# First chunk of a fused FFN, attention, FFN kernel: the low-rank factors behind the x tiles, statistics by pairs of tiles, and another order of the first two weight tiles

## What was changed

The low-rank factors (`lora_p`, `lora_j[0]`) are no longer loaded from ScalarE's queue beside the x tiles, but from SyncE's queue behind them. VectorE takes statistics and the power -1/2 for tiles 0 and 1 first and then for tiles 2 and 3, and normalizes all four tiles itself; ScalarE's share in that and the `shift` vector are gone. TensorE's 60 transposes of the identity become 41, and the 8 behind the transposes of x are gone. On all engines the work of weight tiles 0 and 1 is written out in a new order, with deltas 3, 4 and 5 ahead of the first product, and the gate products of tile 0 in two parts, those with the high part of x first. From weight tile 2 on, nothing is changed.

```diff
-WARM, KEPT_WARM = 60, 8
+WARM = 41
@@ SyncE
             for t in range(CT):
                 sp.dma_start(xres[:, t, :], x_tiles[:, t, :]).then_inc(s_x[t], 16)
-
+            sp.dma_start(LPraw[:], lora_p).then_inc(s_lp_in, 16)
+            sp.dma_start(WF[slot(0)][0:LROWS, 4, 0:LT_WIDTH], lora_j[0]).then_inc(s_lora[0], 16)
@@ GpSimd
                 pool.wait_ge(s_ident, 2)
+                some_rstd(0, 1, 0, 2)
+                pool.wait_ge(s_rstd[0], 1)
                 pool.wait_ge(s_lphi, 1)
                 c = slice(0, D)
                 nc.gpsimd.tensor_tensor(LP[A_LOW, c], LPraw[A_LOW, c], LP[A_LOW, c].bitcast(F32),
                                         ALU.subtract).then_inc(s_lpa, 1)
                 pool.wait_ge(s_lpa, 1)
-                some_rstd(0, 1, 0, CT)
+                some_rstd(0, 2, 2, 2)
+                pool.wait_ge(s_rstd[0], 2)
@@ TensorE
+                if 5 <= d < 9:
+                    pe.wait_ge(s_xlo[0], d - 4)
...
+            def first_products(i, w, x, ks):
+                for k in ks:
+                    mm = pe.matmul(bank[i][:], W[slot(0)][:, 2 * i + w, k * P:(k + 1) * P], XT[:, x, k, :],
+                                   start=((k, w, x) == (0, 0, 0)), stop=((k, x) == (KD - 1, 1)))
+                return mm
+            def first_gate_high():
+                pe.wait_ge(s_xhi[0], CT)
+                pe.wait_ge(s_full, 2)
+                for half in range(2):
+                    pe.wait_ge(s_whi, half + 1)
+                    first_products(0, 0, 0, range(2 * half, 2 * half + 2))
+                for half in range(2):
+                    pe.wait_ge(s_wlo0, half + 1)
+                    first_products(0, 1, 0, range(2 * half, 2 * half + 2))
+            def first_gate_low():
+                pe.wait_ge(s_xlo[0], CT)
+                first_products(0, 0, 1, range(KD)).then_inc(s_gate[0], 1)
+            def first_up():
+                pe.wait_ge(s_full, 3)
+                for w, x in ((0, 0), (1, 0), (0, 1)):
+                    mm = first_products(1, w, x, range(KD))
+                mm.then_inc(s_up[0], 1)
...
-                for d in range(3):
+                turn_x(0, 0, 0)
+                turn_x(0, 0, 1)
+                delta(0)
+                delta(1)
+                turn_x(0, 0, 2)
+                delta(2)
+                turn_x(0, 0, 3)
+                for d in (3, 4, 5):
                     delta(d)
-                for t in range(CT):
-                    turn_x(0, 0, t)
-                for n in range(KEPT_WARM):
-                    pe.matmul(bank[2][:, 0:P], ident[:], ident[:], start=True, stop=True, is_transpose=True)
-                for j in range(HT):
+                first_gate_high()
+                for d in (6, 7, 8):
+                    delta(d)
+                first_gate_low()
+                first_up()
+                delta(9)
+                gate_up(0, 0, 1)
+                down(0, 0, 0)
+                delta(10)
+                for j in range(2, HT):
@@ ScalarE
-                act.dma_start(LPraw[:], lora_p).then_inc(s_lp_in, 16)
-                act.dma_start(WF[slot(0)][0:LROWS, 4, 0:LT_WIDTH], lora_j[0]).then_inc(s_lora[0], 16)
...
                 lora_hi(0)
-                for t in (CT - 2, CT - 1):
-                    act.wait_ge(s_shift, 1)
-                    nc.scalar.activation(XN[:, t, :], xres[:, t, :], ACT.Identity, bias=shift[:, t:t + 1],
-                                         scale=rstd[:, t:t + 1]).then_inc(s_xna, 1)
+                lora_hi(1)
                 input_hi(0, 0, 0)
+                weight_hi(0)
                 input_hi(0, 0, 1)
-                weight_hi(0)
                 input_hi(0, 0, 2)
+                weight_hi(1)
                 input_hi(0, 0, 3)
-                weight_hi(1)
-                lora_hi(1)
+                lora_hi(2)
                 weight_hi(2)
-                lora_hi(2)
...
@@ VectorE
-                for t in range(CT):
-                    dve.wait_ge(s_x[t], 16)
-                    tile_stats(t)
-                some_stats(0, 0, CT)
+                dve.wait_ge(s_x[0], 16)
+                tile_stats(0)
+                dve.wait_ge(s_x[1], 16)
+                tile_stats(1)
+                some_stats(0, 0, 2)
+                dve.wait_ge(s_x[2], 16)
+                tile_stats(2)
+                dve.wait_ge(s_x[3], 16)
+                tile_stats(3)
+                normalized_tile(0, 1, 0)
+                normalized_tile(0, 1, 1)
+                some_stats(0, 2, 2)
+                lora_lo(0)
                 dve.wait_ge(s_lphi, 1)
                 c = slice(D, 2 * D)
                 nc.vector.tensor_tensor(LP[A_LOW, c], LPraw[A_LOW, c], LP[A_LOW, c].bitcast(F32),
                                         ALU.subtract).then_inc(s_lplo, 1)
-                lora_lo(0)
-                dve.wait_ge(s_rstd[0], 1)
-                nc.vector.scalar_tensor_tensor(shift[:], mv[:, 0:CT, 0], -1.0, rstd[:, 0:CT], ALU.mult,
-                                               ALU.mult).then_inc(s_shift, 1)
-                for t in range(CT // 2):
-                    normalized_tile(0, 1, t)
                 weight_full(0)
+                normalized_tile(0, 2, 2)
+                normalized_tile(0, 2, 3)
+                weight_full(1)
+                lora_lo(1)
                 input_lo(0, 0, 0)
                 input_lo(0, 0, 1)
-                weight_full(1)
                 input_lo(0, 0, 2)
+                lora_lo(2)
                 input_lo(0, 0, 3)
                 weight_full(2)
...
```

More of the change, by code:

```diff
@@ L135, in prog @@
         rstd = sb("rstd", [P, TT])
-        shift = sb("shift", [P, CT])
         mask = sb("mask", [P, SEQ])
@@ L222, in prog @@
         s_lphi = sem("s_lphi")
-        s_shift = sem("s_shift")
-        s_xna = sem("s_xna")
         s_lplo = sem("s_lplo")
@@ L313, in deltas_after @@
         def deltas_after(j):
-            if j == 0:
-                return (3, 4), (5, 6, 7), ()
             return [[d for d in (3 * j + 5 + i,) if d < 3 * HT] for i in range(3)]
@@ L508, in first_chunk @@
                                             part(W[slot(0)], i, 0).bitcast(F32), ALU.subtract).then_inc(s_wlo0, 1)
-                second_half(0, 2)
+                second_half(0, 3)
             def rms(t):
@@ L608, in turn_x @@
             def turn_x(n, c, t):
[L610 to L613, removed]
+                pe.wait_ge(s_xn[n], c * CT + t + 1)
                 for k in range(KD):
@@ L650, in gate_or_up @@
                     pe.wait_ge(s_wl[j], 16)
[L651 to L657, removed]
+                if n == 0 and c == 0:
                     pe.wait_ge(s_wlo, 3 * (j - 1) + i + 1)
@@ L661, in gate_or_up @@
                     pe.wait_ge((s_silu, s_mul)[i][n], m)
[L662 to L667, removed]
-                for k, w, x in order:
[L669 to L676, removed]
+                order = [(k, w, x) for k in range(KD) for w, x in ((0, 0), (0, 1), (1, 0))]
@@ L677, in gate_or_up @@
+                for k, w, x in order:
+                    if n == 0 and c == 0 and i == 0 and (k, w, x) == (2, 0, 0):
                         pe.wait_ge(s_wlo, 3 * (j - 1) + 2)
-                    mm = pe.matmul(b[:], W[slot(j, n)][:, 2 * i + w, k * P:(k + 1) * P], XT[:, x, k, :],
+                    mm = pe.matmul(bank[i][:], W[slot(j, n)][:, 2 * i + w, k * P:(k + 1) * P], XT[:, x, k, :],
                                    start=((k, w, x) == order[0]), stop=((k, w, x) == order[-1]))
                 mm.then_inc((s_gate, s_up)[i][n], 1)
+            def first_products(i, w, x, ks):
[3 more added lines that the diff above has]
+                return mm
@@ L799, in first_chunk @@
                         turn_next(0, 0, 1)
-                    if j >= 1:
-                        down(0, 0, j - 1)
+                    down(0, 0, j - 1)
                     for d in third:
@@ L1168, in first_chunk @@
                 lora_hi(0)
-                for t in (CT - 2, CT - 1):
-                    act.wait_ge(s_shift, 1)
-                    nc.scalar.activation(XN[:, t, :], xres[:, t, :], ACT.Identity, bias=shift[:, t:t + 1],
-                                         scale=rstd[:, t:t + 1]).then_inc(s_xna, 1)
+                lora_hi(1)
                 input_hi(0, 0, 0)
+                weight_hi(0)
                 input_hi(0, 0, 1)
-                weight_hi(0)
                 input_hi(0, 0, 2)
+                weight_hi(1)
                 input_hi(0, 0, 3)
-                weight_hi(1)
-                lora_hi(1)
+                lora_hi(2)
                 weight_hi(2)
-                lora_hi(2)
-                for j in range(HT):
+                weight_hi(3)
+                lora_hi(3)
+                weight_hi(4)
+                silu(0, 0, 0)
+                lora_hi(4)
+                weight_hi(5)
+                silu(0, 0, 1)
+                for d in range(6, 11):
+                    weight_hi(d)
+                for j in range(2, HT):
```

(44 more changed lines are left out.)

## The program it belongs to

```python
x = x + 0.5 * ffn(layernorm(x), gate_w, up_w, down_w, gate_a, gate_b, up_a, up_b, down_a, down_b)
x = x + attention(layernorm(x), ...)          # 32 heads, low-rank queries and keys, causal
x = x + 0.5 * ffn(layernorm(x), ...)          # the same weights again

def matmul_lora(x, w, a, b):
    out = einsum('bsd,hd->bsh', x, w)
    return out + einsum('bsr,hr->bsh', einsum('bsd,rd->bsr', x, a), b)

def ffn(x, ...):
    gate = matmul_lora(x, gate_w, gate_a, gate_b)
    up = matmul_lora(x, up_w, up_a, up_b)
    return matmul_lora(silu(gate) * up, down_w, down_a, down_b)
```

## Baseline

| what | before |
|---|---|
| time, median of 3 (lowest to highest) | 890.26 us (890.13 to 891.53) |
| the profiled execution's own time | 891.28 us |
| its span in the profile | 889.5 us |
| TensorE matmul busy | 876.2 us, 98% of the span |
| VectorE, ScalarE, GpSimd busy | 549.3, 473.8, 238.5 us |
| mean granted TensorE clock | 0.995 |
| share of TensorE in the chain that ended last | 91% |

### Its profile

How to read it: one execution, slowest core, us unless ns; L and a number is a source line. 1 busy time by engine, 2 the same in 40 slices (tenths; PEclk the granted TensorE clock), 3 DMA queues, 4 the chain that set the end, 5 groups by cost and what they waited for, 6 DMA issues and landing times.

```text
span 889.5 us, 13305 instructions
## 1 busy us (share of the span) xinstructions
PE 876.2 (98%) x4747; PEld 706.7 (79%) x4747; DVE 549.3 (62%) x1463; ACT 473.8 (53%) x1188; POOL 238.5 (27%) x286
## 2 busy tenths in 40 slices
PE   8999999999998999999999999999999999999998
PEld 8788888888876878787878777787877788888886
DVE  7877463444788677777777777777776721232222
ACT  4333223335698778788788888887876200010000
POOL 3003022140325443534344434434340130000000
PEclk9999999999999899999999999999999999999999
DMA  9985311100201011101110111000015910000001
GB/s 312 353 347 213 142 31 51 57 1 0 75 12 64 21 49 48 43 6 49 48 48 1 48 49 49 13 36 27 28 68 226 427 61 1 0 35 14 1 1 47
DMA packets 17938, 69.00 MB, mean 78 GB/s; under 512 B 2128, under 2 KB 4336, under 8 KB 15056
## 3 DMA queue, kind: packets, MB, share of 16 engines
q1 hardware_dynamic: 17360, 67.08, 20.3%
q10 hardware_dynamic: 512, 1.07, 0.4%
HBM read 48.74 MB, written 19.40 MB: 77 GB/s over the span
## 4 chain that ended last, share of the span: by engine, by line
PE 91%; DVE 4%; ACT 3%; issue 1%; DMA 1%; POOL 0%; SPq 0%; ACTq 0%; POOLq 0%
PE bank L678 27%; PE bank L691 13%; PE bank L911 13%; PE bank L983 9%; PE bank L956 7%; PE bank L935 7%; PE bank L866 2%; PE bank L867 2%; PE bank L868 2%; PE bank L846 2%; PE bank L869 2%; PE bank L870 2%; PE bank L835 1%; PE bank L745 1%; DVE stat L1460 1%; DVE PR L1715 1%
## 5 line engine op out<-in xcount | busy, mean ns | idle before, releaser
L678 PE MATMUL bank<-XT,W 128*128 128x512 f32 x1056 | 251.1, 391 | 1.1 <-ACT XT L1132 0.8
L678 PEld LDWEIGHTS bank<-XT,W 128*128 128x128 f32 x1056 | 196.5, 188 | 42.5 <-issue 1.0
L1288 ACT ACTIVATE PR<-PR,low 128x512 f32<-128x512 f32 (+3 forms) x256 | 142.5, 558 | 54.9 <-DVE low L1704 54.4
L560 POOL TENSOR_TENSOR QF<-QF,SB 64x512 f32<-64x512 f32 x64 | 82.1, 1282 | 238.7 <-DVE SB L1688 236.2
L1158 ACT ACTIVATE S<-bank 128x512 f32<-128x512 f32 x44 | 26.3, 598 | 194.3 <-PE bank L678 194.3
L1704 DVE CUSTOM_DVE_ANT_0 PR<-bank,mask 128x512 f32<-128x512 f32 (+3 forms) x256 | 116.1, 485 | 21.6 <-PE bank L911 18.9
L1529 DVE TENSOR_TENSOR H<-bank,S 128x512 f32<-128x512 f32 x44 | 30.3, 689 | 150.2 <-PE bank L678 150.0
L691 PE MATMUL bank<-W,HH 128*128 128x512 f32 x352 | 109.6, 392 | 1.4 <-issue 1.4
L935 PE MATMUL bank<-ident,PR 128*128 128x128 f32 x640 | 101.6, 275 | 4.3 <-DVE PR L1715 4.0
L1299 ACT COPY PT<-bank 128x512 f32<-128x512 f32 (+1 forms) x192 | 93.6, 512 | 21.7 <-PE bank L935 21.0
L983 PE MATMUL bank<-WVO,OT 128*128 128x512 f32 x384 | 102.2, 403 | 0.0
(11 more groups left out here) (146 smaller groups left out, 1224.2 us busy)
## 6 DMA issues: line engine op xcount, KB each, us to landing
w_scratch<-W SPq DMA_DIRECT2D x11, 1536.0 KB, 7.3
W<-w_scratch SPq DMA_DIRECT2D x11, 1536.0 KB, 9.8
PV<-in_pair_v SPq DMA_DIRECT2D x16, 576.0 KB, 3.8
WF<-in_ffn_w SPq DMA_DIRECT2D x10, 768.0 KB, 13.8
PQ<-in_pair_q SPq DMA_DIRECT2D x16, 448.0 KB, 4.4
WF<-in_lora_j SPq DMA_DIRECT2D x10, 144.0 KB, 12.5
xres<-in_x SPq DMA_DIRECT2D x4, 256.0 KB, 5.5
xres<-in_x SPq DMA_DIRECT2D x1, 1024.0 KB, 16.0
```

What stands on the lines that cost most here:

```text
L560: nc.gpsimd.tensor_tensor(QF[r, h, :], QF[r, h, :], SB2[r, :], ALU.add).then_inc(s_qadd, 1)
L678: mm = pe.matmul(b[:], W[slot(j, n)][:, 2 * i + w, k * P:(k + 1) * P], XT[:, x, k, :], start=((k, w, x) == order[0]), stop=((k, w, x) == o ...
L1288: nc.scalar.activation(PR[u % 4][:, i:i + N], PR[u % 4][:, i:i + N], ACT.Exp, bias=low[:, u % 4, q:q + 1], scale=-1.0, accum_out=sums[:, u ...
```

## Expected

The prediction took TensorE to bound the kernel, busy for 98% of the span. Gains of 0.2, 0.7 and 1.4 us made some 2.3, perhaps 0.2 more, taking 890.3 to about 887.8 us, range 886.2 to 890.5.

## Measured

| what | before | after |
|---|---|---|
| time, median of 12 (lowest to highest) | 890.38 us (890.04 to 891.56) | 889.12 us (887.81 to 890.05) |
| span in the profile, time of that execution | 889.5 us, 891.28 us | 887.5 us, 889.27 us |
| TensorE matmul busy | 876.2 us | 872.7 us |
| mean granted TensorE clock | 0.995 | 0.994 |

The medians differ by 1.3 us. The forecast was 887.8 us.

A forecast was written before the change was run, and what follows sets the result against it.

The forecast's parts named there:

- the start of that tile carries to the end: TensorE has no gap from weight tile 2's gate products (33.20 us) onward, so bringing them forward should reach the end.
- the first product would start at about 15.1 us, 0.2 earlier: Start of the kernel: tiles 2 and 3 transposed by 13.4 us, first product near 15.1, a gain of 0.2 us.
- they would land later: Before the first product: the low-rank factors land later, with no size given, while the products' start hardly moves.
- Deltas 3 to 5 were taken to fit into idle time: Ahead of the first product: the three deltas stand in time that was idle or filled, worth about 0.7 us.
- strongest counter-case: From 8 to 15 us sparse TensorE work may bring the slow rate, giving back 3.4 us and ending at 891.2.
- the order would win 2.1 us: Between first product and weight tile 2: 0.7 us from deltas 3 to 5 and 1.4 from idleness before the down product.
- the idle time ahead of the down product: TensorE's 1.42 us wait before the first down product should vanish, as that product comes behind all products of tile 1.
- perhaps 0.2 more: Within the gate products before weight tile 2: a small wait might go too, perhaps 0.2 us more.
- a chance of 0.60: Whole kernel: faster by over 0.2% had chance 0.60, within 0.2% 0.32, slower by over 0.2% 0.08.

## Review

### Why the prediction was right in its number and wrong in its sum

The kernel became 1.3 us faster (890.38 to 889.12 us), where 2.5 us were forecast. Two causes of about the same size made the measured gain. One is none of the forecast's terms: by the medians 0.6 to 1.0 us of the 1.3 come from the addresses of the buffers. The other is the changed code, which at the old addresses brought 0.7: its order won 1.2 and its new beginning gave some 0.5 of that back. The removed `shift` vector moved every later buffer 32 bytes down, and the attention's repeated work then ran 0.3% faster, 28.85 instead of 28.93 us for four units. The old kernel with nothing but these addresses took 889.61 us against 890.57; the changed kernel with the old addresses took 889.89 and kept only 0.7 us of gain. The intervals of both ratios reach 1.0, but much of that scatter is TensorE's clock: between executions of equal mean clock the addresses are worth 0.8 to 1.0 us in both kernels. The traces say the same. Between the starts of weight tile 2 and of the second FFN the old kernel with the new addresses is 0.93 us quicker than the old kernel (33.54 to 704.05 us against 33.20 to 704.64), with the clock lowered for the same time in between. Which buffer's address it is, and why, was not tried.

The forecast had said that TensorE bounds the kernel from the gate products of weight tile 2 on, so that the start of that tile carries to the end. This held as far as the traces can tell: with the new order alone tile 2 started 1.04 us ahead of the old kernel and the wait of 3.3 us near 288 us ended 1.05 ahead; with TensorE kept busy it was 1.72 and 1.75. Behind that wait the lead changes with the clock, which differs between executions, and with the attention's drift. In the two traces of the old and the changed kernel themselves tile 2 starts at the same time (33.20 and 33.27), so all of the 2.0 us between their spans is from these two.

It had said that the first product would start at about 15.1 us, 0.2 earlier. This is the step that failed. It started at 17.64, and at 16.64 to 17.84 in the four traces with the new beginning, against 15.30 to 16.08 in the three of the old kernel. Three things that the forecast mis-sized add up:

- The factors, now loaded behind x, were copied at 9.32 us instead of 5.84. The forecast had said only that they would land later, and had kept the start of the products all the same. Everything on the way to tiles 2 and 3 stood behind them: GpSimd's subtraction, its second power, delta 0 and the first weight addition on VectorE. Besides, VectorE's subtraction for delta 0 now ran beside GpSimd's and took 1.36 us; it took 0.55 in the old kernel, where GpSimd's had ended 1.8 us before, and 0.54 with the factors loaded beside x again, where GpSimd's had ended too. That x came 2.1 us earlier (first statistics at 3.45 instead of 5.53 us) did not help the first product. Loading the factors beside x again only moved the wait to x: first product at 17.84, 888.97 us, the clock having fallen in that trace too.
- Deltas 3 to 5 were taken to fit into idle time, a gain of 0.7 us. Their factors weren't ready in that time. With the old beginning and the new order alone TensorE idled 1.47 us ahead of them and the first product came at 17.32 us, though part of that may come from the order in which that kernel's ScalarE made the factors.
- TensorE's clock fell, the risk that the forecast had named as its strongest counter-case and priced at 3.4 us. After 2.65 us of idleness ahead of delta 0, itself behind only 8 transposes and 0.35 us of waiting, the granted clock was 0.50, 1.2 GHz, through the last transposes of x, deltas 3 to 5 and the first products; eight of those took 2.78 us instead of 2.00. With 30 transposes of the identity put into the gaps the clock stayed at 1.00, and the kernel took 887.82 us: the fall had cost 1.2 to 1.3 us. "TensorE: Matmul & The Clock Gate" in the Trainium skill, section "HAM oscillation — how this bites in real kernels", describes a kernel whose TensorE waits some 3 to 5 us for loads between short bursts of matmuls and is throttled again in each wait. The trace agrees that waits between sparse work lower the clock; here a wait of 2.65 us went before it.

It had said that the order would win 2.1 us between the first product and tile 2 (0.7 for the deltas, 1.4 for the idle time ahead of the down product), perhaps 0.2 more. At full clock this stretch shrank from 17.9 to 14.8 us, by 3.1. The idle 1.42 us did vanish, the 0.7 us of deltas left the stretch, and besides them the first twelve products of the old kernel had been slow: 3.38 us for what took 2.75 us from tile 2 on. The remaining 0.3 us are spread over the stretch.

So the errors cancelled in part. The new order alone, with the old beginning, gave 1.2 us (890.57 to 889.39). By the traces it won 3.1 us between first product and tile 2 and lost 1.6 ahead of it, when it is compared with an execution of the old kernel in which x arrived at the same time (first product at 17.32 against 15.70, first statistics at 5.93 and 5.95). The whole changed code, at the old addresses, gave 0.7. The new loads, statistics and fewer fillers therefore cost about 0.5 us instead of bringing anything, if the ScalarE order of that comparison is passed over, and the fall of the clock, worth 1.2 to 1.3, is more than enough to account for that. That the number 887.8 came within 1.3 us of 889.1, and inside its range, was partly luck: the addresses, which the forecast had not thought of, filled part of the hole. The gain, 0.14% by the medians and 0.19% by the ratio, is below the 0.2% to which the forecast had given a chance of 0.60.

### What to carry to other kernels

Before moving a small product into "idle" time ahead of the critical one, look up when its operands are ready: an in-order engine makes everything behind it wait. When transposes that keep TensorE busy are removed, check the granted clock of every stretch up to the first dense products, and put fillers into gaps like those of 1.99, 2.65 and 3.18 us behind which it fell here. When a change removes or adds a buffer, compare the steady part of the kernel in both traces first, since a gain far from the change may be the addresses; an unused buffer of the removed one's size, which puts the old addresses back, tells it apart in one run. And when the times of one kernel stand in groups, compare executions of equal mean clock.

### What the runs showed of the hardware

- Placement alone changed TensorE's pace in the attention: OT at byte 36224 (a multiple of 128) gave 28.85 us for four units in the traces of all four kernels so placed; at 36256 and 36288 the same work took 28.92 to 28.93 us in the four others. All later buffers moved along, so no alignment rule of one buffer is shown.
- Under the same opening transposes TensorE sped up at different moments: from 6.0 to 7.5 us it ran 17 of them in the changed kernel's trace and 9 in that of the kernel before. The Trainium skill ("TensorE: Matmul & The Clock Gate", Part 1: The HAM clock gate, "What's actually happening") says that the window in which the chip watches TensorE runs on its own and doesn't restart with the kernel; by that rule executions should differ at each fall of the clock. The traces agree: after the same wait of 3.30 us the mean granted clock over 6.5 us was 0.56 in the traced execution of the kernel before and 0.74 in that of the changed one, worth 1.1 us. Executions of the kernel before alone differ in the same way, by about 1.2 us between those at a mean clock of 0.998 and of 0.995 or 0.996 (890.5 and 891.7 us).
- VectorE's 32x384 subtraction took 0.54 to 0.55 us alone and 1.31 to 1.37 us while GpSimd worked on a subtraction of its own (GpSimd 10.51 to 11.77 us, VectorE 10.81 to 12.17 us in the changed kernel).
